# Attention maxima subtracted by a row of the queries instead of by a matmul of their own

## The edit

From the third group on (`FR = 2`) the maxima are no longer subtracted by matmuls of their own. In the keys, where each pair of heads shares 32 partitions, the first row of the slot that belongs to the other head holds -1 in place of 0, and the queries exist twice (`qT`, `q2T`), so that the row which meets it can hold the maxima of head 0 in one and of head 1 in the other. The first scores then contain the product of that row too, and VectorE adds it back to the maxima from the normalised input. The maxima are turned as fp32, copied to SBUF, written to DRAM and read back into those rows of `qT` and `q2T`. The lists of calls on all engines keep their first part and are otherwise in another order; several waits that other waits already imply are gone from TensorE's list.

```diff
+        def in_rows(g):
+            return g.n >= FR
...
+            def spread_maxima(g):
+                sp.wait_ge(a_mT.sem, a_mT.of(g))
+                if g.has(FR + 2):
+                    sp.wait_ge(max_in[g.p].sem, max_in[g.p].of(turn(g), back=1))
+                sp.dma_start(max_d[g.p], mq[:]).then_inc(max_out.sem, 16)
+                sp.wait_ge(max_out.sem, max_out.of(g))
+                sp.wait_ge(a_q2T.sem, a_q2T.of(g))
+                for e, q in enumerate((qT, q2T)):
+                    sp.dma_start(q[HD * (1 - e)::32, g.p, :].rearrange("r (b s) -> r b s", b=G),
+                                 max_d[g.p].rearrange("(r b e) s -> e r b s", r=R, b=G)[e]).then_inc(max_in[g.p].sem, 16)
...
+            def a_row_maxima(g):
+                dve.wait_ge(a_max[0].sem, a_max[0].of(g))
+                dve.wait_ge(a_max[1].sem, a_max[1].of(g))
+                dve.wait_ge(a_mxT.sem, a_mxT.of(g, back=1))
+                for e in range(HR):
+                    last = nc.vector.scalar_tensor_tensor(
+                        mr[:, :, e::HR], xn[0][:, g.p, HD * (1 - e)::32].rearrange("p (b r) -> p r b", r=R),
+                        float(HD) ** -0.5, mx[:, :, e::HR], ALU.mult, ALU.add)
+                last.then_inc(a_mxs.sem, 1)
...
             a_highest(g[2], 1)
-            a_split_maxima(g[2])
+            a_row_maxima(g[2])
...
                 nc.scalar.activation(qT[:, g.p, :], pa(g)[:, 2, :], ACT.Copy, scale=float(HD) ** -0.5).then_inc(a_qT.sem, 1)
+                if in_rows(g):
+                    nc.scalar.activation(q2T[:, g.p, :], pa(g)[:, 2, :], ACT.Copy, scale=float(HD) ** -0.5).then_inc(a_q2T.sem, 1)
...
             def a_maxima(g):
                 act.wait_ge(a_mxT.sem, a_mxT.of(g))
+                if in_rows(g):
+                    if g.has(FR + 1):
+                        act.wait_ge(max_out.sem, max_out.of(g, back=1))
+                    nc.scalar.activation(mq[:], pa(g)[0:R * G * HR, 0, 0:S], ACT.Copy).then_inc(a_mT.sem, 1)
+                    return
...
             def a_turn_maxima(g, *readers):
                 free(*readers)
                 pe.wait_ge(a_mxs.sem, a_mxs.of(g))
+                if in_rows(g):
+                    pe.transpose(pa(g)[0:R * G * HR, 0, 0:S], mr[:].rearrange("p r i -> p (r i)"), ident[:]).then_inc(a_mxT.sem, 1)
+                    return
...
                 if q == 0:
-                    pe.wait_ge(a_mT.sem, a_mT.of(g))
+                    if in_rows(g):
+                        pe.wait_ge(max_in[g.p].sem, max_in[g.p].of(turn(g)))
+                    else:
+                        pe.wait_ge(a_mT.sem, a_mT.of(g))
...
+                        if in_rows(g):
+                            for r in range(R):
+                                rows = slice(32 * r, 32 * r + 32)
+                                last = pe.matmul(pa(g)[0:NK, r, at:at + S], kT[rows, g.p, e, b, :],
+                                                 (q2T if e else qT)[rows, g.p, b * S:(b + 1) * S], start=True, stop=True)
+                            continue
...
     for h in range(H):
+        keys[:, h, 0, 1 - h % HR] = -1.0
         keys[:, h, :, h % HR] = grouped[..., h * HD:(h + 1) * HD].transpose(0, 3, 2, 1)
```

One round of TensorE's list, as an example of the new order:

```diff
             b_layer(g[9], 1)
-            b_layer(g[9], 2)
             a_values(g[10])
             e_experts(g[7], 2, (c_weighed, g[7], 2))
+            b_layer(g[9], 2)
+            b_layer(g[9], 3)
             a_turn_out(g[10])
-            b_layer(g[9], 3)
             c_turns(g[8], (c_weighed, g[7], 3))
-            a_turn_rows(g[12], (a_prT[1], g[10]))
             b_layer(g[9], 4)
+            a_turn_rows(g[12])
+            c_project(g[8])
             a_turn_maxima(g[11], (a_att, g[10]))
-            c_project(g[8])
             b_layer(g[9], 5)
-            a_scores(g[12], 0, (a_mT, g[11]))
-            e_experts(g[7], 3, (c_x3, g[8]), (c_yT, g[8]))
+            a_scores(g[12], 0, (a_mT, g[11]), (a_q2T, g[12]))
+            e_experts(g[7], 3, (c_x3, g[8]))
             b_layer(g[9], 6)
-            a_scores(g[12], 1, (a_max[0], g[12]))
             d_turns(g[8], (c_weighed, g[7], 4))
             b_layer(g[9], 7)
+            a_scores(g[12], 1, (a_max[0], g[12]))
             d_gate_scores(g[8])
             b_layer(g[9], 8)
```

More of the change, by code:

```diff
@@ L48, in of, with __init__ @@
         return g.n * self.per + ((self.per if k is None else k) - back * self.per)
+class Later(Signal):
+    def __init__(self, signal, first):
+        self.sem, self.per, self.first = signal.sem, signal.per, first
+    def of(self, g, k=None, back=0):
+        return super().of(g, k, back) - self.first * self.per
 class Norm:
@@ L76, in build @@
     W = G * D
-    assert S == 128 and D == 128 and W == 512 and NG % 2 == 0 and NG >= 6
+    FR = 2
+    assert HR == 2 and S == 128 and D == 128 and W == 512 and NG % 2 == 0 and NG >= 6
     es = ExitStack()
@@ L106, in build @@
         mT = sb("mT", [128, S], BF16)
+        mq = sb("mq", [R * G * HR, S])
+        q2T = sb("q2T", [128, 2, W])
+        max_d = nc.dram_tensor("max_d", [2, R * G * HR, S], F32, kind="Internal").ap()
         sel = sb("sel", [128, G * HR, NK], BF16)
@@ L248, in build @@
         a_mT = signal("a_mT")
+        a_q2T = Later(signal("a_q2T"), FR)
+        max_out = Later(signal("max_out", 16), FR)
+        max_in = [signal(f"max_in{p}", 32) for p in range(2)]
         a_score = [signal(f"a_score{q}") for q in range(2)]
@@ L386, in build, with turn @@
         s_weighed, s_sum, s_out = [Counted(s.sem, ("scalar",)) for s in (s_weighed, s_sum, s_out)]
+        def in_rows(g):
+            return g.n >= FR
+        def turn(g):
+            return Group((g.n - FR) // 2)
         def shared(ln, g):
@@ L516, in _ @@
             load_keys(g[3])
+            spread_maxima(g[2])
+            load_context(g[4])
+            load_values(g[2])
+            load_context(g[5])
+            plug(g[2])
+            load_values(g[3])
+            load_context(g[6])
             load_rows(g[5])
-            load_values(g[2])
-            plug(g[2])
-            load_context(g[4])
+            plug(g[3])
             load_keys(g[4])
+            load_values(g[4])
             load_rows(g[6])
-            load_context(g[5])
@@ L524, in _ @@
-            load_values(g[3])
-            plug(g[3])
+            spread_maxima(g[3])
+            plug(g[4])
+            load_context(g[7])
             load_keys(g[5])
-            plug(g[4])
+            load_values(g[5])
             load_rows(g[7])
-            load_values(g[4])
+            spread_maxima(g[4])
+            plug(g[5])
+            load_context(g[8])
+            store(g[0])
             load_keys(g[6])
-            load_values(g[5])
-            plug(g[5])
-            store(g[0])
@@ L534, in _ @@
-            load_context(g[6])
+            load_values(g[6])
             load_rows(g[8])
+            spread_maxima(g[5])
+            plug(g[6])
+            load_context(g[9])
             store(g[1])
[L537 to L540, removed]
             load_keys(g[7])
+            load_values(g[7])
             load_rows(g[9])
+            spread_maxima(g[6])
+            plug(g[7])
+            load_context(g[10])
@@ L543, in _ @@
             store(g[2])
-            load_values(g[7])
-            load_context(g[9])
+            load_keys(g[8])
+            load_values(g[8])
             load_rows(g[10])
-            plug(g[7])
-            load_keys(g[8])
+            spread_maxima(g[7])
             plug(g[8])
+            load_context(g[11])
+            store(g[3])
             load_keys(g[9])
+            load_values(g[9])
             load_rows(g[11])
-            load_context(g[10])
+            spread_maxima(g[8])
@@ L553, in _ @@
             plug(g[9])
-            store(g[3])
-            load_values(g[8])
-            load_context(g[11])
+            load_context(g[12])
+            store(g[4])
+            load_keys(g[10])
+            load_values(g[10])
             load_rows(g[12])
[L558 to L561, removed]
+            spread_maxima(g[9])
             plug(g[10])
-            load_context(g[12])
+            load_context(g[13])
@@ L564, in _ @@
+            store(g[5])
             load_keys(g[11])
-            store(g[5])
+            load_values(g[11])
             load_rows(g[13])
+            spread_maxima(g[10])
+            plug(g[11])
+            load_context(g[14])
+            store(g[6])
             load_keys(g[12])
-            load_context(g[13])
-            plug(g[11])
-            store(g[6])
+            load_values(g[12])
             load_rows(g[14])
-            load_values(g[11])
-            load_keys(g[13])
-            load_rows(g[15])
@@ L579, in _ @@
             store(g[7])
+            load_keys(g[13])
             load_values(g[13])
+            load_rows(g[15])
+            plug(g[13])
+            spread_maxima(g[12])
+            store(g[8])
+            load_keys(g[14])
             load_values(g[14])
```

(249 more changed lines are left out.)

482 lines of the change are left out of this document (226 added, 256 removed).

## What the kernel has to compute

```python
x = x + xattn(ctx, layernorm(x), mask, b)
# in xattn, with H = 8 heads and depth = 16:
Q = split_heads(query, H) * depth ** (-0.5)
K, V = split_heads(ctx[..., :128], H), split_heads(ctx[..., 128:], H)
logits = einsum('bhqd,bhkd->bhqk', Q, K) + b[0]
logits = logits + -1e30 * (1.0 - mask)
weights = softmax(logits, axis=-1)
out = einsum('bhqk,bhkd->bhqd', weights, V)
x = x + ffn(layernorm(x))
x = x + depool(layernorm(x), ctx)
x = x + experts(layernorm(x))
```

## Baseline

| | |
|---|---|
| time, median of 3 (lowest, highest) | 534.43 us (528.72, 536.6) |
| profiled execution, span | 529.3 us |
| TensorE busy | 489.3 us, 92% |
| VectorE busy | 442.1 us, 84% |
| ScalarE busy | 341.8 us, 65% |
| GpSimd busy | 344.4 us, 65% |
| matmuls `ps<-mT,sel` (the subtraction) | 512, 31.0 us busy, mean 222 ns |
| the four operations of `a_split_maxima`, mean | 409, 256, 350 and 412 ns, 16 of each |
| DMA, mean | 53 GB/s |
| load of `xa`, store of `xo`, 256 KB each, issue to landing | 2.9 us, 2.8 us (medians) |

### Its profile

The page is one execution under the profiler, slowest core; times in us unless marked ns, Lnnn a source line. Parts: engine busy times, 40 slices in busy tenths (PEclk is TensorE's granted clock), DMA queues, the critical chain, the costliest instruction groups (busy, mean ns, idle before and its releaser), DMA issues.

```text
span 529.3 us, 14960 instructions
## 1 busy us (share of the span) xinstructions
PE 489.3 (92%) x5490; PEld 306.4 (58%) x5490; DVE 442.1 (84%) x1428; ACT 341.8 (65%) x732; POOL 344.4 (65%) x595
## 2 busy tenths in 40 slices
PE   3677989999999999999999999999999999999976
PEld 2663576656565666656665655656565566554443
DVE  7776678888898999888898989888889876779796
ACT  2546777877768667867787566768575767754311
POOL 6448114787685769878484947669667386567762
PEclk9976999999999999999999999999999999999988
DMA  7350212013041120140403021050102000000001
GB/s 214 106 159 26 77 42 62 32 46 102 21 112 36 44 80 1 32 122 2 115 2 96 1 77 48 25 144 28 46 3 77 27 1 2 27 1 22 0 20 41
DMA packets 14193, 28.04 MB, mean 53 GB/s; under 512 B 3656, under 2 KB 5032, under 8 KB 14120
## 3 DMA queue, kind: packets, MB, share of 16 engines
q1 hardware_dynamic: 13672, 26.60, 17.3%
q10 hardware_dynamic: 448, 0.48, 0.3%
HBM read 22.80 MB, written 4.24 MB: 51 GB/s over the span
## 4 chain that ended last, share of the span: by engine, by line
PE 46%; DVE 10%; issue 3%; POOL 1%; ACT 1%; DVEq 0%; POOLq 0%
PE ps L2354 12%; PE ps L2418 12%; PE ps L2247 3%; PE ps L2299 3%; PE ps L2365 3%; PE ps L2347 2%; PE ps L2316 2%; PE ps L2385 2%; PE ps L2386 2%; DVE weighed L1207 2%; DVE h L1129 2%; PE ps L2274 1%; DVE xo L1225 1%; PE ps L2324 1%; DVE pick L1099 1%
## 5 line engine op out<-in xcount | busy, mean ns | idle before, releaser
L2418 PE MATMUL ps<-w_T,y4T 128*128 128x512 f32 x256 | 125.9, 617 | 3.5 <-DVE weighed L1207 3.3
L2354 PE MATMUL ps<-h,w 128*128 128x512 f16 x512 | 120.1, 379 | 0.5 <-DVE h L1129 0.5
L1793 ACT ACTIVATE h<-ps 128x512 f16<-128x512 f32 x128 | 74.5, 593 | 59.6 <-PE ps L2354 45.5
L1129 DVE SCALAR_TENSOR_TENSOR h<-ps,h 128x512 f16<-128x512 f32 x128 | 85.9, 681 | 15.4 <-ACT h L1793 14.1
L711 POOL TENSOR_TENSOR sum<-weighed 128x512 f32<-128x512 f32 x59 | 75.3, 1277 | 27.6 <-DVE weighed L1207 27.6
L671 POOL TENSOR_TENSOR ve<-mv,eps 128x4 f32<-128x4 f32 x64 | 14.7, 230 | 110.2 <-DVE mv L1053 110.0
L1207 DVE TENSOR_TENSOR weighed<-ps,wgt 128x1024 f32<-128x1024 f32 x59 | 71.7, 1216 | 14.7 <-PE ps L2418 14.2
L2354 PEld LDWEIGHTS ps<-h,w 128*128 128x128 f16 x512 | 47.6, 98 | 58.1 <-issue 8.6
L1759 ACT ACTIVATE prT<-ps,maskT 77x1024 f32<-77x1024 f32 x64 | 67.4, 1102 | 15.7 <-PE ps L2303 15.7
L2418 PEld LDWEIGHTS ps<-w_T,y4T 128*128 128x128 f32 x256 | 45.3, 192 | 46.6 <-issue 35.5
L676 POOL TENSOR_TENSOR rs<-ve,neg_half 128x4 f32<-128x4 f32 x64 | 65.6, 1025 | 8.6
(11 more groups left out here) (157 smaller groups left out, 929.7 us busy)
## 6 DMA issues: line engine op xcount, KB each, us to landing
cx<-in_ctx SPq DMA_DIRECT2D x16, 320.0 KB, 4.5
vx<-in_values SPq DMA_DIRECT2D x16, 320.0 KB, 4.8
kT<-in_keys SPq DMA_DIRECT2D x16, 308.0 KB, 3.3
xa<-in_x SPq DMA_DIRECT2D x16, 256.0 KB, 2.9
out_x<-xo SPq DMA_DIRECT2D x16, 256.0 KB, 2.8
plugs<-plug_d SPq DMA_DIRECT2D x16, 77.0 KB
w_T<-in_weights SPq DMA_DIRECT2D x1, 592.0 KB, 4.2
weighed<-in_weights SPq DMA_DIRECT2D x1, 592.0 KB, 5.9
```

The costliest lines, as they stand in the source:

```text
L1129: last = nc.vector.scalar_tensor_tensor(h[:, 1, (k - 1) % FC, :], src, 0.0, h[:, 0, (k - 1) % FC, :], ALU.max, ALU.subtract)
L1793: last = nc.scalar.activation(h[:, 0, (k - 1) % FC, :], src, ACT.Relu)
L2354: last = pe.matmul(pb(g, k), w2[:, i, c * 128:(c + 1) * 128], h1[:, g.p, part, i, :], start=(i == 0 and part == 0), stop=(i == FC - 1 and ...
L2418: last = pe.matmul(pm(g, j)[:, half, :], y4T[:, g.p, j * S:(j + 1) * S], w_moeT[:, half * 512:(half + 1) * 512], start=True, stop=True)
```

## Timing with the edit

Run time went down by 1.2%.

The changed kernel takes 525.74 us (median of 4, 522.23 to 526.62) where the kernel before takes 532.71 us beside it (median of 4, 528.72 to 536.6). The ratio is 0.988, 95% interval 0.9837 to 0.9922: faster by 1.2%, 6 to 7 us.

A forecast was written before the change was run, and what follows sets the result against it. The prediction took TensorE to bound the kernel where the change acts. Its 4.7 us from slots less the turn and 1.7 us of idle time made 6.4 us; 534.4 less 6.4 gave 528 us, range 518 to 537.

The forecast's parts named there:

- TensorE bounds, and a removed matmul is worth its slot: From 80 to 400 us TensorE is busy 315.1 of 320 us, so every matmul removed gains its slot.
- The 8 slots of each of 14 groups: On TensorE, four removed bf16 matmuls share a 0.06 us slot; eight slots make 0.48 us a group, 6.7 us in all.
- The turn of the maxima in fp32 instead of bf16: On TensorE, an fp32 transpose of up to 0.20 us replaces a 0.06 us bf16 matmul, giving back at most 2.0 us.
- Slots less turn: On TensorE, the gain from removed matmuls less the cost of the fp32 transpose of the maxima: 4.7 us.
- The term of 1.7 us: TensorE idle time won as two VectorE operations replace four (1.43 us a group), together with the remade order: 1.7 us.
- the sum of 6.4 us: The whole predicted gain, taken from 534.4 us to give 528 us.
- The way through DRAM is hidden: Maxima's write, wait and two reads take some 6 us, within 11.9 us between turn and weights in the third group.
- The strongest way to the other side: Round trip stands behind SyncE's loads and stores, comes late; TensorE idles over 1 us in each of 14 groups: 546 us.

## Looking back

### Why the prediction was right, and which term was not

The main cause of the 1.2% is that TensorE, 98.5% busy from 80 to 400 us before the change, no longer issues 32 bf16 matmuls a group for the maxima. With such matmuls put back into the changed kernel, weighted with zeros, its ratio to the kernel before went from 0.988 to 1.0036, and ten rounds of the loop (the last FFN layer of the third group to that of the thirteenth) from 293.5 to 299.1 us. With the new subtraction alone in the old order of calls the kernel already took 524.64 us, ratio 0.988. The forecast of 528 us met the measured 525.74 us in part by luck: its terms were wrong in opposite directions, as the second to fourth points below show.

- *TensorE bounds, and a removed matmul is worth its slot, not its busy time.* Right. The mean of one was 222 ns and 448 went; as four share a slot, the worth was 7.8 us and not the 99 us that the product gives. The Trainium skill, "TensorE: Matmul & The Clock Gate", section "The mechanism" of its part on packing small matmuls, says that matmuls in different row groups run at the same time, and the trace agrees: four of 24 rows each held the engine for 0.07 us. In the same page the section "Back-to-back issue gap" gives, for 128 columns at the full clock, N ÷ 2.4 plus 2.5 ns or 56 ns as the gap of a lone matmul, and about 81 ns a matmul in a stream with its weight loads. The slot of four measured here, 70 ns, lies between these figures for one.
- *The 8 slots of each of 14 groups are worth 6.7 us.* A little small: one was read as 0.06 us from a single start. By the period of a block of fp32 matmuls, 0.29 us before and 0.22 us after, it is 0.07 us, so 7.8 us; the kernel with the slots put back was 5.6 us slower in ten rounds, the same.
- *The turn of the maxima in fp32 instead of bf16 gives back at most 2.0 us.* The bound held and was loose: 0.12 us against 0.06 us each, 0.8 us over 14 groups. Slots less turn are 7.0 us, where the prediction had 4.7. The term of 1.7 us that follows made up for this, and that was luck: the sum of 6.4 us met the measured 6 to 7 us with one part too small by 2.3 us and one too large.
- *1.7 us of TensorE's idle time from VectorE's relief and the remade order.* This term failed for the whole time. The new order with the old subtraction made the kernel 0.8% slower (ratio 1.0084), and on top of the new subtraction it gave nothing (0.988 with and without it). Idle time did go in the middle: from 6.0 to 3.1 us between 121.5 and 420 us. But the order alone took back more than that: its third group was 1.7 us later, and its end 2.9 us longer. Three casts a group put back on VectorE (5.5 us in all) left the ten rounds at 293.5 us, so in the new order VectorE's relief shows no gain; in the old order it was not tried alone. The term was a share of the idle time given to two causes without a row that said so.
- *The way through DRAM is hidden.* Right: no wait for it in the changed kernel. Its size was near: 6 us estimated, about 4.5 us from the copy to the first weights where it was the last thing waited for. The strongest way to the other side, the trip late by over 1 us in every group, did not come about. Its price of 546 us does not follow from that wait: 14 waits of 1 us on the forecast of 528 us make 542 us, and 546 us needs 1.3 us each. The trip was late once in one kernel, the one with the new subtraction and the old order, for 3.0 us; the granted clock then stood at 0.50 for 2 us and at 0.83 for 4 us more.

The ten rounds fell by 7.7 us, of which slots less turn explain 5.0 us (ten times 0.56 less 0.06). The other 2.7 us is less idle time. Either part of the change alone gives nearly all of it or more: the new order with the old subtraction gains 2.5 us in these rounds, and the new subtraction in the old order 8.2 us, 3.2 us more than its slots. The two don't add, since either leaves TensorE about 3 us idle from 121.5 to 420 us. What in the new subtraction frees the old order was not isolated; before, all 5.7 us of TensorE's waits there were for VectorE, with the new subtraction in the old order 2.2 us. In the whole time the new order spends its share again. With the old subtraction its third group was 1.7 us later than before, although the granted clock of the first 50 us was higher (0.97 against 0.85). At the end, all four kernels with the new order wait 3.3 to 3.6 us for the last normalisation (3.31 us in the changed one, 0.6 us before), and the last 16 matmuls of the experts then take 9.76 us in the changed kernel and not 8.74 us, so that the sixteenth group's last FFN layer lies 39.4 us before the end and not 37.6 us. Which of the moved calls does that was not tried.

### What to carry to other kernels

Price a removed matmul by the start of what follows it, with and without, where the engine is full; for matmuls that share the array in row groups, busy time and means overstate it many times over. Where an engine is full, moving work to a transfer can pay even by way of DRAM, as long as the row that needs it stands far enough behind the copy: where TensorE came to it 1.6 us behind the start of the copy it waited 3.0 us, and where it stood 11.9 us behind it did not wait. A remade order wants a run of its own: here it was delivered with a gain that the other half of the change made alone.

### What the runs showed of the hardware

The clock in the head differs from run to run. Windows from 50 to 60 us of the kernel before and then of the changed one (length, busy time of PE, PEld, DVE, ACT, POOL, granted clock, DMA share, GB/s):

```profile
50.00:60.00 10.00, 9.40 (x172) 6.87 (x172) 7.87 (x19) 6.54 (x12) 3.42 (x4) 0.88 0.10 24
```

```profile
50.00:60.00 10.00, 9.99 (x146) 8.07 (x146) 6.93 (x12) 5.98 (x16) 5.98 (x7) 0.54 0.72 173
```

The changed kernel ran most of this stretch at the lower level of 1.2 GHz, behind a wait of 2.85 us at 43 us that the kernel before has too (2.86 us), and was 2.2 us late at the third group's last layer. That the change did this is not shown: with VectorE's work put back, all else alike, the same stretch ran at 1.00, and with the slots put back at 0.89. Four executions of the changed kernel with mean clocks of 0.970, 0.980, 0.981 and 0.970 took 526.4, 525.0, 522.2 and 526.6 us. The Trainium skill, "TensorE: Matmul & The Clock Gate", section "What's actually happening", says that the point at which the clock changes varies from run to run. The mean clocks here, which differ between executions of one kernel, agree; the times don't follow the mean clock alone, as 525.0 and 522.2 us at 0.980 and 0.981 show. So of two single profiles a difference of 2 to 3 us in the head says little, and rounds at the full clock are the better measure.

VectorE's operations on SBUF took other times in another order, with the same shapes. First the groups in the kernel before, then in the one with the order alone:

```profile
L1116 DVE TENSOR_TENSOR xb<-att,xa 128x512 f32<-128x512 f32 x16 | 11.8, 737 | 0.1
...
L1177 DVE TENSOR_TENSOR gp<-ge,gr 128x32 f32<-128x32 f32 x16 | 7.9, 493 | 0.5
...
L1087 DVE CAST mxb<-mx 128x32 bf16<-128x32 f32 x16 | 6.5, 409 | 0.4
```

```profile
L1183 DVE TENSOR_TENSOR xb<-att,xa 128x512 f32<-128x512 f32 x16 | 15.0, 935 | 0.4
...
L1141 DVE CAST mxb<-mx 128x32 bf16<-128x32 f32 x16 | 3.4, 211 | 0.8
...
L1244 DVE TENSOR_TENSOR gp<-ge,gr 128x32 f32<-128x32 f32 x16 | 3.2, 201 | 0.6
```

The cast went from 409 to 211 ns and `gp` from 493 to 201 ns, while `xb` went from 737 to 935 ns; the operation `h<-ps,h`, which reads PSUM, stayed at 681 ns. The Trainium skill, "GPSIMD Engine Reference", section "Key points", says that GpSimd shares its SBUF interfaces with VectorE and contends with VectorE operations that have two SBUF inputs or run in a 2-port mode. That fits `xb` and `gp`, which have two inputs in SBUF; the cast has one, and no row here shows its mode. That contention is the cause is not shown: no run here took GpSimd's work away. Whatever the cause, the four splitting operations that took 1.43 us a group before take 0.86 us (the sum of their means) in the new order, so a duration read in one order is no safe price in another.
